# A graph layer and a routed expert layer on one core: a wait in the middle of each early group of gathers

## The chip, the cores and the metric

The program runs on one core of a Trainium2 chip. The metric is the device time of one launch in microseconds (us). The kernel before took 911.51 us, the median of three runs (910.07 to 914.78).

## The reference

The input is x, 128 blocks of 128 tokens with 128 features, and an adjacency matrix of 128 x 128 for each block. A graph layer (adjacency times normalised x, 128 to 512, an RMS norm with SiLU, 512 to 128) is added to x. Then an expert layer chooses 2 of 16 experts for each token by a gate, applies them (128 to 256, ReLU, 256 to 128), adds their weighted results to the token, normalises the sum, and adds that to the token again.

```python
def reference(x, adj, ...):
    x = x + _L0_gnn_ref(_layernorm(x, axis=-1), adj, ...)
    x = x + _L0_ffn_ref(_layernorm(x, axis=-1), ...)
    return x

def _L0_gnn_ref(x, adjacency, epsilon, W1, b1, rms_weight, W2, b2):
    neighbor_sum = jnp.einsum('bnm,bmd->bnd', adjacency, x)
    agg = epsilon * x + neighbor_sum
    h = jnp.einsum('bnd,dh->bnh', agg, W1) + b1
    h = jax.nn.silu(_rmsnorm(h, rms_weight))
    out = jnp.einsum('bnh,hd->bnd', h, W2) + b2
    return out

def _L0_ffn_ref(x, gate_w, gate_b, w1, b1, w2, b2, gamma, beta):
    gate_logits = x @ gate_w + gate_b
    topk_vals, topk_idx = jax.lax.top_k(gate_logits, K)
    topk_w = jax.nn.softmax(topk_vals, axis=-1)
    h = jax.nn.relu(jnp.einsum('bsh,ehf->bsef', x, w1) + b1)
    expert_out = jnp.einsum('bsef,efh->bseh', h, w2) + b2
    sel = jnp.take_along_axis(expert_out, topk_idx[:, :, :, None], axis=2)
    moe = jnp.sum(topk_w[..., None] * sel, axis=2)
    y = x + moe
    mu = jnp.mean(y, axis=-1, keepdims=True)
    var = jnp.var(y, axis=-1, keepdims=True)
    return (y - mu) / jnp.sqrt(var + EPS) * gamma + beta
```

## The kernel before

All arithmetic is in float32. There are 16384 tokens, taken in NG = 32 groups of four blocks (GB = 4), so 512 tokens a group. The work has three stages that overlap at their borders.

**Stage one** runs the graph layer and the gate, one group a step. POOL (GpSimd) ends each step with eight scatters (L510): an indirect DMA of 128 rows for each of the four blocks and two choices (TOPK = 2) puts the normalised token row, with its gate weight, into the list of its expert in `dispatched`. In every second group POOL waits after four scatters (`BURST = 4`, the lines above L510) until these have landed.

**Stage two** works through the lists in tiles of 256 rows. There are NT = 143 tile steps. SyncE (SP) loads a tile's rows (`tin`) and its expert's weights (`wts`) into a ring of six. TensorE transposes the rows (L668), multiplies by the first weights (L679), adds the second bias (L689) and multiplies by the second weights (L694). VectorE copies the transposed rows out (L1235) and weighs the results into `tout` (L1255), which SP stores to `results`. The counter `t_out` counts the tiles for which VectorE has done this.

**Stage three** brings the two results of each token back, group by group. POOL issues eight gathers a group (L532), each an indirect DMA of 128 rows of 128 floats (64 KB), by indices in `place`. They go to a ring of RINGM = 9 buffers, six in `work` and three in `rows`. VectorE adds the two results of each token (`add_up`, L1306) once all eight gathers of the group have landed (`moe_in`), takes the moments (L1020), ScalarE normalises (L868, counter `p_n`), VectorE applies gamma (L1320) and adds the token (L1331), and SP stores the group.

What sets POOL's order in stage three is one queue: groups 0 to 31 in a row, eight gathers each. At the start of a group it may wait for several things. Ahead of group 0, of each group in SEGS and of group ALONE it waits until `t_out` has reached the count of tiles that the group's results need. Every fourth group waits for its indices. From group 9 on a group waits for its buffer (`p_n` of the group nine before). And groups 1 to 23 wait until the group just before has landed in full; from ALONE = 24 on they don't.

VectorE and ScalarE take stage three in one instruction order with stage two. From tile step MIX_FROM = 49 on, four tile steps are written for each group (MIXED = 23 groups, 0 to 22, in this way), with the group's add behind the first of the four. A wait of that add for its gathers holds back the tile steps that are written behind it. The groups from 23 on come after the last tile step.

Of the kernel before, what the change touches and what calls it, by code (L numbers as in the profile page):

```python
# [6 lines left out]
GB = 4  # L7
# [5 lines left out]
TOPK = 2  # L13
# [21 lines left out]
ALONE = MIXED + 1  # L35
RINGM = 9
# [4 lines left out]
BURST = 4  # L41
# [6 lines left out]
def gnn_moe(nc, x, adj_t, eps, w1, b1, rms_w, w2, b2, gate_w, gate_b, w_exp, w2_exp, b2_exp, gamma, beta, out):  # L48
# [9 lines left out]
    with ctx:  # L58
# [6 lines left out]
        def ring_of(name, n):  # L65
            return [sem(f"{name}{k}") for k in range(n)]
# [210 lines left out]
        moe_in = ring_of("moe_in", RINGM)  # L277
# [11 lines left out]
        def count(i, n, per=1, each=RING):  # L289
            return per * n if i is None else i * (per * each) + per * n  # L290

        def has(i, g, n=NG):
            return i is not None or 0 <= g < n

        def pipeline(eng, step, first, lead, turns, last, each=RING):
            for t in range(first, lead):
                step(None, t)
            if turns:
                with eng.Fori(0, turns) as i:
                    for k in range(each):  # L300
                        step(i, lead + k)
            for t in range(lead + turns * each, last):
                step(None, t)
# [7 lines left out]
        def moe_of(g):  # L311
            k = g % RINGM
            part, k = (room, k) if k < ROOM_M else (more_room, k - ROOM_M)
            n = GB * TOPK * D
            return part[:, k * n:(k + 1) * n].rearrange("p (j c d) -> p j c d", j=GB, c=TOPK)
# [21 lines left out]
        def _(sp):  # L337
# [36 lines left out]
            def places_of(entries, at, hi, lo=0):  # L374
                _, got = nc.values_load_multi_w_load_instructions(
                    entries[0:1, bass.ds(at, 1), lo:hi].rearrange("p t q -> p (t q)"),
                    engines=[mybir.EngineType.SP], min_val=0, max_val=E * CAP,
                    skip_runtime_bounds_check_because="the table holds rows of the tile list alone")
                return got
# [31 lines left out]
            for n in range(EARLY):  # L411
                if n >= RING2:
                    sp.wait_ge(t_out, n - RING2 + 1)
                tile_load(n, *places_of(first_table, n, 2))
                if n == EARLY - 3:
                    sp.wait_ge(pad_done, 1)
                    _, starts = nc.values_load_multi_w_load_instructions(
                        pad_row[0:1, 0:E // 2], engines=[mybir.EngineType.SP], min_val=0, max_val=E * CAP)
                if n >= EARLY - 3:
                    for r in starts[3 * (n - EARLY + 3):3 * (n - EARLY + 4)]:  # L420
                        sp.dma_start(pad_rows(r), pad[:]).then_inc(padded, 16)
# [47 lines left out]
        @block.gpsimd  # L469
        def _(pool):  # L470
            nc.gpsimd.memset(ident[:], 0.0).then_inc(ini, 1)
            nc.gpsimd.memset(ln_eps[:], LN_EPS).then_inc(made, 1)
            nc.gpsimd.memset(ln_eps4[:], 4 * LN_EPS).then_inc(made, 1)
            nc.gpsimd.memset(ones_f[:], 1.0).then_inc(made, 1)
            pool.wait_ge(ini, 1)
            nc.gpsimd.affine_select(out=ident[:], in_=ident[:], compare_op=ALU.not_equal, fill=1.0, base=0,
                                    pattern=[[-1, P]], channel_multiplier=1).then_inc(made, 1)
            nc.gpsimd.memset(ones_b[:], 1.0).then_inc(made, 1)

            nc.gpsimd.memset(before[:], 0.0).then_inc(ini2, 1)  # L480
            nc.gpsimd.memset(rows[:], 0.0).then_inc(ini2, 1)
            nc.gpsimd.memset(pad[:], 0.0).then_inc(ini2, 1)
            nc.gpsimd.memset(carry[:, RING - 1], 0.0).then_inc(made2, 1)
            nc.gpsimd.iota(iota_e[:], pattern=[[1, E]], base=0, channel_multiplier=0).then_inc(made2, 1)
            nc.gpsimd.iota(base_i[:], pattern=[[CAP, E]], base=0, channel_multiplier=0).then_inc(made2, 1)
            nc.gpsimd.iota(above_i[:], pattern=[[CAP, E]], base=CAP, channel_multiplier=0).then_inc(made2, 1)
            nc.gpsimd.memset(tout[:], 0.0).then_inc(made2, 1)
            nc.gpsimd.iota(iota_ti[:], pattern=[[P, 2]], base=0, channel_multiplier=1).then_inc(made2, 1)
            pool.wait_ge(ini2, 3)
            nc.gpsimd.affine_select(out=before[:], in_=before[:], compare_op=ALU.is_gt, fill=-1.0, base=0,  # L490
                                    pattern=[[1, P]], channel_multiplier=-1).then_inc(made2, 1)
            for values, full, back in ((cap_t[:], CAP_T, (1 - E) * CAP_T), (jump[:, 1], 1, 1 - E)):
                nc.gpsimd.memset(values[:, :, 0:E - 1], float(full)).then_inc(made2, 1)
                nc.gpsimd.memset(values[:, 0:NS - 1, E - 1:E], float(back)).then_inc(made2, 1)
                nc.gpsimd.memset(values[:, NS - 1:NS, E - 1:E], float(full)).then_inc(made2, 1)
            nc.gpsimd.memset(hot[:], 0.0).then_inc(made2, 1)
            pool.wait_ge(made2, N_MADE2)

            def step(i, t):
                g = t - 3  # L500
                if has(i, g):
                    k = g % RING
                    pool.wait_ge(slot_done, count(i, g + 1))
                    pool.wait_ge(tanh_done, count(i, g + 1))
                    pool.nop(nofuse=True)
                    for n in range(GB * TOPK):
                        if n == BURST and g % 2:
                            pool.wait_ge(scattered[k], count(i, g // RING, 16 * GB * TOPK, 1) + 16 * n)
                            pool.nop(nofuse=True)
                        nc.gpsimd.indirect_dma_start(  # L510
                            dispatched, bass.IndirectOffsetOnAxis(slot_i[:, k, n:n + 1], 0),
                            rows[:, k, n // TOPK, n % TOPK, :], None).then_inc(scattered[k], 16)

            pipeline(pool, step, *P1)

            pool.wait_ge(x1_done, NG)
            pool.wait_ge(first_kept, 16 * RING2)
            pool.wait_ge(need_done, 2)
            _, needs = nc.values_load_multi_w_load_instructions(
                need[0:1, :], engines=[mybir.EngineType.Pool], min_val=FIRST, max_val=NT + LAG)  # L520
            for g in range(NG):
                if g == 0 or g in SEGS or g == ALONE:
                    pool.wait_ge(t_out, needs[len([c for c in SEGS if c <= g or g == ALONE])])
                if g % PG == 0:
                    pool.wait_ge(place_done, g // PG + 1)
                if g >= RINGM:
                    pool.wait_ge(p_n, g - RINGM + 1)
                if 1 <= g < ALONE:
                    pool.wait_ge(moe_in[(g - 1) % RINGM], 16 * GB * TOPK * ((g - 1) // RINGM + 1))
                pool.nop(nofuse=True)  # L530
                for n in range(GB * TOPK):
                    nc.gpsimd.indirect_dma_start(  # L532
                        moe_of(g)[:, n // TOPK, n % TOPK, :], None, results,
                        bass.IndirectOffsetOnAxis(place[:, g, n:n + 1], 0)).then_inc(moe_in[g % RINGM], 16)
# [201 lines left out]
        def _(act):  # L736
# [111 lines left out]
            for t in range(2, 7):  # L848
                tile_step(None, t)
            act.wait_ge(pad_done, 1)  # L850
            _, starts = nc.values_load_multi_w_load_instructions(
                pad_row[0:1, E // 2:E], engines=[mybir.EngineType.Activation], min_val=0, max_val=E * CAP)
            for t in range(7, 11):
# [533 lines left out]
```

## Time and profile before

| | before |
|---|---|
| median of three runs | 911.51 us |
| the profiled execution, whole | 911.51 us |
| its span | 909.6 us |
| TensorE matmul busy | 754.4 us (83%) |
| VectorE busy | 596.7 us (66%) |
| ScalarE busy | 551.5 us (61%) |
| POOL busy | 505.8 us (56%) |
| DMA, mean over the span | 155 GB/s |

The profile is of one execution, and its times count from the start of the span. Busy time of POOL is that of its instructions alone, here nearly all indirect DMAs: what it waits between them is not in it. The idle time in brackets in a timeline is that just before the instruction, and the name behind it is what is thought to have ended it; "issue" means that nothing was found. A gather's bar on POOL is the time in which POOL prepares it. The transfer lands later, and the timeline doesn't show when.

### The profile page before, as it was taken

To read this page: it belongs to the slowest core of one execution; us is meant where nothing else is said; L and a number is where in the kernel's file an instruction comes from. 1 tells how busy PE (TensorE), PEld (TensorE's weight loads), DVE (VectorE), ACT (ScalarE), POOL (GpSimd) and SP (SyncE) were. 2 spreads that over 40 slices of the span, in tenths; PEclk is the share of its full clock that TensorE was granted. 3 is DMA by queue.
4 is the path that set the end of the run, shared out by engine and by line. 5 is a ranking of instruction groups with operands and counts; after the bars stand their busy time and mean duration, and the time that the engine had idled before them with its cause. 6 is when DMAs were issued, how large, how long until landed. Compare 5 with 4: busy or idle time off the path is not lost. (4 is left out here: it accounts for less than half of the span.)

```text
span 909.6 us, 15722 instructions
## 1 busy us (share of the span) xinstructions
PE 754.4 (83%) x3649; PEld 497.3 (55%) x3650; DVE 596.7 (66%) x2164; ACT 551.5 (61%) x1123; POOL 505.8 (56%) x539
## 2 busy tenths in 40 slices
PE   5899999999999979986888999999989999890000
PEld 4455555555555545544566777777767777670000
DVE  3678878888888848773774666676766766553323
ACT  2799999999999969875222233445444454442221
POOL 2006666666666654666600655655565565567774
PEclk9999999999999979997898999999999999995555
DMA  4354444444444420114565777778877777863222
GB/s 148 133 206 150 156 155 156 153 141 147 156 155 158 143 96 31 45 46 119 141 186 150 186 195 193 205 209 218 220 208 217 221 217 216 219 162 97 74 86 78
DMA packets 136677, 140.77 MB, mean 155 GB/s; under 512 B 18323, under 2 KB 112291, under 8 KB 136358
## 3 DMA queue, kind: packets, MB, share of 16 engines
q1 hardware_dynamic: 117750, 102.67, 37.8%
q0 software_dynamic: 16384, 34.11, 13.4%
q10 hardware_dynamic: 2480, 3.34, 1.1%
q14 instruction: 47, 0.39, 0.1%
q8 instruction: 16, 0.26, 0.1%
HBM read 74.57 MB, written 65.49 MB: 154 GB/s over the span
## 5 line engine op out<-in xcount | busy, mean ns | idle before, releaser
L510 POOL DMA_INDIRECT dispatched<-rows,slot_i x256 | 245.7, 960 | 199.3 <-issue 151.2
L532 POOL DMA_INDIRECT work<-results,place x184 | 181.4, 986 | 156.0 <-issue 76.6
L839 ACT ACTIVATE hid<-bank,wts 128x256 f32<-128x256 f32 x286 | 120.0, 471 | 228.4 <-PE bank L679 225.3
L694 PE MATMUL bank<-w_all,hid 128*128 x1144 | 169.3, 292 | 0.0
L1255 DVE SCALAR_TENSOR_TENSOR tout<-bank,gate,tin 128x128 f32<-128x128 f32 x274 | 83.5, 347 | 120.2 <-PE bank L694 116.5
L679 PE MATMUL bank<-tut,wts 128*128 128x256 f32 x572 | 152.8, 391 | 11.0 <-DVE tut L1235 8.3
L694 PEld LDWEIGHTS bank<-w_all,hid 128*128 128x128 f32 x1144 | 141.7, 195 | 17.6 <-issue 0.9
L558 PE MATMUL bank<-agg,w_sb 128*128 128x512 f32 x256 | 124.7, 610 | 0.0
L573 PE MATMUL bank<-work,w_sb 128*128 128x512 f32 x256 | 118.2, 605 | 3.8 <-ACT work L824 3.8
L679 PEld LDWEIGHTS bank<-tut,wts 128*128 128x128 f32 x572 | 100.1, 195 | 21.8 <-DVE tut L1235 9.9
L532 POOL DMA_INDIRECT rows<-results,place x72 | 71.8, 998 | 38.5 <-issue 28.4
L1131 DVE SCALAR_TENSOR_TENSOR work<-bank,b_sb,rms_b 128x512 f32<-128x512 f32 x128 | 87.6, 742 | 7.9 <-PE bank L558 7.5
L573 PEld LDWEIGHTS bank<-work,w_sb 128*128 128x128 f32 x256 | 49.5, 194 | 67.8 <-issue 55.3
L824 ACT ACTIVATE work<-work,rms_sb 128x512 f32<-128x512 f32 x128 | 84.6, 711 | 0.4
L783 ACT ACTIVATE rows<-xs,nb,rs 128x256 f32<-128x256 f32 x128 | 66.2, 591 | 11.0 <-issue 5.0
L558 PEld LDWEIGHTS bank<-agg,w_sb 128*128 128x128 f32 x256 | 46.8, 193 | 46.9 <-issue 46.9
L668 PE MATMUL bank<-ident,tin 128*128 128x128 f32 x286 | 58.4, 287 | 15.3 <-DMA tin<-dispatched 13.8
L1235 DVE COPY tut<-bank 128x256 f32<-128x256 f32 x143 | 59.4, 416 | 10.1 <-PE bank L668 9.8
L800 ACT ACTIVATE xn<-xs,nb,rs 128x128 f32<-128x128 f32 x128 | 52.6, 488 | 4.7 <-DVE nb L1031 4.7
L1020 DVE BATCH_NORM_STATS2 bn<-xs 128x6 f32<-128x256 f32 x128 | 48.4, 420 | 9.6 <-DMA xs<-in_x 6.3
L668 PEld LDWEIGHTS bank<-ident,tin 128*128 128x128 f32 x286 | 33.9, 144 | 23.5 <-DMA tin<-dispatched 18.3
L868 ACT ACTIVATE adj_sb<-work,nb,rs 128x128 f32<-128x128 f32 x92 | 39.4, 485 | 10.8 <-issue 5.7
(190 smaller groups left out, 1005.6 us busy)
## 6 DMA issues: line engine op xcount, KB each, us to landing
tin<-dispatched SPq DMA_DIRECT2D x143, 132.0 KB, 2.8
wts<-in_w_exp SPq DMA_DIRECT2D x143, 129.0 KB
results<-tout SPq DMA_DIRECT2D x26, 704.0 KB, 3.2
results<-tout SPq DMA_DIRECT2D x137, 128.0 KB, 2.2
xs<-in_x SPq DMA_DIRECT2D x32, 256.0 KB, 3.0
adj_sb<-in_adj_t SPq DMA_DIRECT2D x32, 256.0 KB, 3.2
out<-agg SPq DMA_DIRECT2D x32, 256.0 KB, 3.1
dispatched<-rows,slot_i POOLq DMA_INDIRECT x256
```

The lines of the kernel that those rows point to most:

```text
L510: nc.gpsimd.indirect_dma_start(dispatched, bass.IndirectOffsetOnAxis(slot_i[:, k, n:n + 1], 0), rows[:, k, n // TOPK, n % TOPK, :], None). ...
L532: nc.gpsimd.indirect_dma_start(moe_of(g)[:, n // TOPK, n % TOPK, :], None, results, bass.IndirectOffsetOnAxis(place[:, g, n:n + 1], 0)).th ...
L558: nc.tensor.matmul(h_ps[c][:, :], w1_sb[:, c * P:(c + 1) * P], agg[:, t % RING], start=True, stop=True).then_inc(h_done, 1)
L573: last = nc.tensor.matmul(out_ps[:, :], w2_sb[:, c, :], work[:, g % RING, c, :], start=(c == 0), stop=(c == HC - 1))
L668: last = nc.tensor.transpose(tut_ps[n % 2][:, a * P:(a + 1) * P], tin[:, k, a, 0:D], ident[:])
L679: last = nc.tensor.matmul(hid_ps[n % 2][:, c * TILE:(c + 1) * TILE], wts[:, k, c * P:(c + 1) * P], tut[:, n % 2, :], start=True, stop=True)
L694: last = nc.tensor.matmul(exp_ps[n % 2][:, a * D:(a + 1) * D], hid[:, n % 2, c, a * P:(a + 1) * P], w2_all[:, c, bass.ds(e, D)], start=Fal ...
L783: last = nc.scalar.activation(rows[:, k, j, :, 0:D], xs[:, bass.ds(count(i, g, GB) + j, 1), :].broadcast_to([P, TOPK, D]), ACT.Identity, b ...
L824: nc.scalar.activation(z, z, ACT.Silu, scale=rms_sb[:, c:c + 1]).then_inc(s_done, 1)
L839: last = nc.scalar.activation(hid[:, n % 2, c, :], hid_ps[n % 2][:, c * TILE:(c + 1) * TILE], ACT.Relu, bias=wts[:, k, F + c:F + c + 1], s ...
L1131: nc.vector.scalar_tensor_tensor(out=work[:, k, c, :], in0=h_ps[c][:, :], scalar=b1_sb[:, c:c + 1], in1=rms_b[:, k], op0=ALU.add, op1=ALU. ...
L1255: last = nc.vector.scalar_tensor_tensor(out=into[:, k, a, :], in0=exp_ps[n % 2][:, a * D:(a + 1) * D], scalar=gate[:, n % 2, a:a + 1], in1 ...
```

## The change

In groups below ALONE, POOL waits ahead of the fifth gather of a group until the group's first four gathers have landed. The semaphore is the group's own, `moe_in[g % RINGM]`, and the count is 64 above what the earlier uses of that buffer have left. The waits at a group's start stay. Groups 24 to 31 are as before.

```diff
--- before.py
+++ after.py
@@ -529,6 +529,8 @@
                     pool.wait_ge(moe_in[(g - 1) % RINGM], 16 * GB * TOPK * ((g - 1) // RINGM + 1))
                 pool.nop(nofuse=True)
                 for n in range(GB * TOPK):
+                    if g < ALONE and n and n % BURST == 0:
+                        pool.wait_ge(moe_in[g % RINGM], 16 * (GB * TOPK * (g // RINGM) + n))
                     nc.gpsimd.indirect_dma_start(
                         moe_of(g)[:, n // TOPK, n % TOPK, :], None, results,
                         bass.IndirectOffsetOnAxis(place[:, g, n:n + 1], 0)).then_inc(moe_in[g % RINGM], 16)
```

All 256 gathers stay on POOL in their order, and no other engine's instructions change. POOL where stage three starts, before. `place` holds the indices, `work` and `rows` are the buffers, `moe_in0` and so on the landings of one buffer, and x7 stands for seven equal instructions:

```order
L519 TENSOR_LOAD need [waits need_done,first_kept,x1_done]
L519 ISA x22
L532 DMA work<-results,place 128x128 [waits t_out,place_done]
L532 DMA work<-results,place 128x128 x7
L532 DMA work<-results,place 128x128 [waits moe_in0]
L532 DMA work<-results,place 128x128 x7
L532 DMA work<-results,place 128x128 [waits t_out,moe_in1]
L532 DMA work<-results,place 128x128 x7
```

The same place with the change:

```order
L519 TENSOR_LOAD need [waits need_done,first_kept,x1_done]
L519 ISA x22
L534 DMA work<-results,place 128x128 [waits t_out,place_done]
L534 DMA work<-results,place 128x128 x3
L534 DMA work<-results,place 128x128 [waits moe_in0]
L534 DMA work<-results,place 128x128 x3
L534 DMA work<-results,place 128x128 [waits moe_in0]
L534 DMA work<-results,place 128x128 x3
L534 DMA work<-results,place 128x128 [waits moe_in1]
L534 DMA work<-results,place 128x128 x3
```

Each run of eight has become two of four, and the second waits for the first on the same buffer's semaphore.

POOL at the border between groups 22, 23 and 24, before. Group 24 is the first into `rows` here:

```order
L532 DMA work<-results,place 128x128 [waits p_n,moe_in3]
L532 DMA work<-results,place 128x128 x7
L532 DMA work<-results,place 128x128 [waits p_n,moe_in4]
L532 DMA work<-results,place 128x128 x7
L532 DMA rows<-results,place 128x128 [waits p_n,t_out,place_done]
L532 DMA rows<-results,place 128x128 x7
L532 DMA rows<-results,place 128x128 [waits t_out,p_n]
L532 DMA rows<-results,place 128x128 x7
```

And with the change:

```order
L534 DMA work<-results,place 128x128 [waits p_n,moe_in3]
L534 DMA work<-results,place 128x128 x3
L534 DMA work<-results,place 128x128 [waits moe_in4]
L534 DMA work<-results,place 128x128 x3
L534 DMA work<-results,place 128x128 [waits p_n,moe_in4]
L534 DMA work<-results,place 128x128 x3
L534 DMA work<-results,place 128x128 [waits moe_in5]
L534 DMA work<-results,place 128x128 x3
L534 DMA rows<-results,place 128x128 [waits p_n,t_out,place_done]
L534 DMA rows<-results,place 128x128 x7
L534 DMA rows<-results,place 128x128 [waits t_out,p_n]
L534 DMA rows<-results,place 128x128 x7
```

Groups 22 and 23 have the wait in their middle, and group 24 has none: neither in its middle nor for the landing of group 23.

## Rows read from the trace of the kernel before

**Rows 1.** The page's busy tenths, the span in 40 slices: one digit each.

```profile
PE   5899999999999979986888999999989999890000
...
POOL 2006666666666654666600655655565565567774
...
DMA  4354444444444420114565777778877777863222
```

**Rows 2.** The chain of waits, end of the program: start us, us, what.

```profile
822.86 1.13 POOL rows L532
...
899.26 2.50 DMA work<-results,place
...
901.79 0.70 DVE work L1306
...
906.42 0.69 DVE agg L1331
```

**Rows 3.** POOL's timeline: start us, us, engine, line, operation, tiles, count [idle before].

```profile
502.19 0.98 POOL L532 DMA_INDIRECT work<-results,place  x1 [49.78 <-DVE tout L1255]
...
515.46 1.17 POOL L532 DMA_INDIRECT work<-results,place  x1 [2.97 <-DMA work<-results,place]
...
807.50 0.94 POOL L532 DMA_INDIRECT work<-results,place  x1 [3.47 <-issue]
...
817.49 0.94 POOL L532 DMA_INDIRECT rows<-results,place  x1 [0.30 <-issue]
```

**Rows 4.** POOL's timeline, first gathers of four groups behind their gaps.

```profile
580.50 1.20 POOL L532 DMA_INDIRECT rows<-results,place  x1 [2.70 <-issue]
...
620.10 0.94 POOL L532 DMA_INDIRECT work<-results,place  x1 [2.90 <-DMA rows<-results,place]
...
741.05 0.94 POOL L532 DMA_INDIRECT work<-results,place  x1 [3.91 <-DMA rows<-results,place]
...
794.02 0.94 POOL L532 DMA_INDIRECT work<-results,place  x1 [3.89 <-issue]
```

**Rows 5.** Groups by line, POOL, 502 to 817.4 us: busy, mean ns, idle before.

```profile
L532 POOL DMA_INDIRECT work<-results,place x144 | 141.8, 985 | 143.8 <-issue 64.4 <-DVE tout L1255 49.8 <-DMA work<-results,place 22.8
L532 POOL DMA_INDIRECT rows<-results,place x48 | 47.9, 999 | 31.2 <-issue 21.4 <-DMA rows<-results,place 6.3 <-DVE tout L1255 3.5
```

**Rows 6.** VectorE's timeline: the adds of groups 0, 21 and 22.

```profile
572.10 0.68 DVE L1306 TENSOR_TENSOR work<-work 128x512 f32<-128x512 f32 x1
...
793.29 0.69 DVE L1306 TENSOR_TENSOR work<-work 128x512 f32<-128x512 f32 x1 [3.37 <-DMA work<-results,place]
...
806.45 0.69 DVE L1306 TENSOR_TENSOR work<-work 128x512 f32<-128x512 f32 x1 [1.38 <-DMA work<-results,place]
```

**Rows 7.** POOL's timeline in the first stage: a scatter behind a mid-group wait.

```profile
86.60 0.96 POOL L510 DMA_INDIRECT dispatched<-rows,slot_i  x1 [2.08 <-DMA dispatched<-rows,slot_i]
```

**Rows 8.** Busy time by stretch, then granted clock, DMA share and GB/s.

```profile
80.00:380.00 300.00, 291.48 (x1128) 162.12 (x1127) 236.12 (x974) 281.15 (x515) 188.51 (x197) 0.98 0.39 133
502.00:620.00 118.00, 113.26 (x688) 86.83 (x688) 76.37 (x239) 46.81 (x114) 72.29 (x72) 1.00 0.75 200
620.00:741.00 121.00, 114.45 (x698) 87.88 (x697) 84.27 (x271) 58.30 (x150) 71.32 (x72) 1.00 0.80 217
...
830.00:899.00 69.00, 0.00 (x0) 0.00 (x0) 21.90 (x46) 13.62 (x35) 52.81 (x54) 0.50 0.28 82
```

**Rows 9.** TensorE's timeline ahead of and behind the stall at group 21.

```profile
789.21 1.03 PE L679 MATMUL bank<-tut,wts 128*128 128x256 f32 x4
...
794.37 2.08 PE L679 MATMUL bank<-tut,wts 128*128 128x256 f32 x4 [1.96 <-DVE tut L1235]
...
798.99 1.62 PE L679 MATMUL bank<-tut,wts 128*128 128x256 f32 x4
```

**Rows 10.** Busy time by stretch behind that stall; after POOL: clock, DMA share, GB/s.

```profile
794.40:798.40 4.00, 4.00 (x13) 2.95 (x14) 1.68 (x6) 1.79 (x5) 3.09 (x4) 0.50 0.79 203
...
801.00:805.00 4.00, 4.00 (x28) 3.43 (x28) 2.22 (x8) 1.39 (x4) 2.42 (x3) 1.00 0.88 238
```

## The prediction, made before the changed kernel ran

> **What bounds the kernel now.** I read the busy tenths first [rows 1]. TensorE and the DMA engines are full until slice 36 of 40, and then only POOL keeps its seven tenths: the kernel has a tail after its matmuls. The chain of waits [rows 2] says what fills that tail. From 822.86 us to 899.26 us it is one POOL gather behind another, then the landing of the last (2.50), and some 7.4 us of VectorE and ScalarE work on the last group. No tile and no matmul is in it. So the end is set by the moment at which POOL starts the gathers of group 24, plus a fixed tail of 909.6 - 817.49 = 92.1 us.
>
> Next, what sets that moment. POOL's timeline [rows 3] has group 0 starting at 502.19, group 1 at 515.46, group 23 at 807.50 and group 24 at 817.49. Inside a group a gather follows the one ahead after 0.30 us. Between groups (up to 23) POOL stands until all eight gathers of the group before have landed. Those 23 gaps are 2.70 to 3.91 us [rows 4]. The 192 gathers of groups 0 to 23 take 141.8 + 47.9 = 189.7 us [rows 5]. The idle time ahead of them is 143.8 + 31.2 us, of which 49.8 us stand ahead of group 0; of the 125.2 us that are left, 168 ordinary steps of 0.30 to 0.32 take some 52.6, so the 23 gaps take 72.6 us, 3.16 each. 189.7 + 125.2 is the whole 315 us from 502.19 to 817.49: in this stretch POOL waits for nothing but its own landings. **POOL is the bound from 502 us to the end**, although every share of busy time points to TensorE.
>
> The tile side has slack. VectorE's add of a group [rows 6] comes at 572.10 for group 0, 57 us after its gathers have landed at about 515. It stands still first at group 21 (3.37 us before 793.29), then at group 22 (1.38 us before 806.45). So the tile side steps at (789.92 - 572.10) / 21 = 10.4 us a group, POOL at 13.3 (305.31 / 23), and the start of 57 us is used up just at the end.
>
> **What the change adds.** It moves no instruction and removes none. In each of groups 0 to 23, after its fourth gather, POOL waits until four have landed: 24 more waits. Behind the wait stand the other four gathers of the group on POOL's queue, and behind them every later group. VectorE's add waits for them, and so for a while do the tile steps behind that add in VectorE's order. No other work hides the wait, since POOL has none.
>
> The trace has no wait inside a group of gathers. Its nearest rows are two. The gap at a group's end is the same wait (the last gather issued, then its landing) in the same stage: 2.97 at the first and 2.90 at the ninth, mean 2.92 over the first nine, and 3.31 over the fourteen after them (72.6 less 26.3, by 14) [rows 3, 4]. The scatters of the first stage have the very wait of the change, after four of eight: 2.08 us [rows 7]. They go the other way, from the chip's buffers to DRAM, though, and run beside 133 GB/s rather than 200 to 217 [rows 8]. Each new wait takes the place of one step of 0.30 us.
>
> The gap moves with traffic: 2.92 at 200 GB/s, 3.31 at 217 [rows 4, 8]. In the idle tail (82 GB/s) a landing takes 2.50 us from the issue [rows 2]. A gather itself is 0.94 us of that, and POOL goes on some 0.73 us after VectorE starts on a landed group (794.02 against 793.29 [rows 4, 6]), which makes an idle gap of 2.50 - 0.94 + 0.73 = 2.29 us. The change spreads the same bytes over a longer time. A group's step would be eight gathers of 0.99, six steps of 0.31 and two gaps of 2.7, which is 15.2 us. By the shapes in the code it moves four tiles of 132 + 129 + 128 KB (rows, weights, result), eight gathers of 64 KB and a store of 256 KB, 2.38 MB, or about 157 GB/s. That lies between 82 and 200, so I take 2.70 us for the stretch in which the tile side is held back, and 2.92 for the stretch before it.
>
> When is it held back? Group g then lands at 502.2 + 15.6 (g + 1) and its add is due at 572.1 + 10.4 g. They meet between groups 10 and 11, where now they meet at 21.
>
> **The sum.** New waits: 10 x (2.92 - 0.30) + 14 x (2.70 - 0.30) = 26.2 + 33.6 = 59.8 us. Old gaps: the first nine stay, the fourteen others fall from 3.31 to 2.70, so -8.5 us. Start of group 24: +51.3 us. The tail of 92.1 us stays: its 64 gathers have no new wait, and its own start has cover. Group 24 waits for the results of the last tiles as well, and now it starts 0.30 us after group 23's last gather, 11.0 us after the add of group 22 (806.45), so that condition was met by then; with the new wait there are some 13 us between them. 909.6 + 51.3 = 960.9 us of span; around the span lie 1.9 us (911.51 for the profiled execution, which is also the median), so **963 us**.
>
> Two costs on the tile side are put at nothing, for POOL covers them. One is the clock. In the stall at group 21 TensorE stood 1.96 us, and four matmuls of L679 took 2.08 us behind it in place of 1.03 [rows 9]; the granted clock was 0.50 from 794.4 to 798.4, which is 1.2 of 2.4 GHz, and 1.00 again from 801 [rows 10]. The first tile after the stall took 4.62 us (794.37 to 798.99 [rows 9]) where the period of an undisturbed group, 10.4 us, gives 2.6; with part of the next tile I estimate a loss of 2.9 us per stall. About twelve groups would have it, and 10.4 + 2.9 = 13.3 us is still under POOL's 15.2. The other is a gain: loads of tiles that now wait beside a burst of eight may land sooner. It shortens a side that then waits for POOL anyway, so it is worth nothing.
>
> Here a rule of the Trainium skill speaks. "DMA: Bandwidth & Descriptors", section "Rules for kernel authors", advises issuing a DMA early and waiting late, since its fixed setup cost then overlaps; this change waits early, with nothing to overlap. The same page's section "Anatomy of one DMA — SWDGE (gpsimd) path" gives the time of one such DMA as 2.0 us and bytes / 436e3, which for 64 KB is an estimate of 2.15 us, beside the 2.50 of the idle tail here. By it the cost would not depend on how full the queues are, which the trace denies in this stage.
>
> **The rivals.**
> Gaps as large as now (chance 0.17). If the landing is decided by what is queued at that moment and not by the mean traffic, both gaps stay 3.16: 24 x (3.16 - 0.30) = +68.6, **980 us**. For it: the gap ahead of group 22 was 3.89 just as the tile side stood still [rows 4, 6]. Against it: the smaller gaps of the first nine groups.
> Gaps at the idle price (0.13). With 2.29 for all 47: 24 x 1.99 - 23 x 0.87 = 47.8 - 20.0 = +28, **939 us**. For it: DMA share falls in step with the tile side. Against it: 157 GB/s is not 82.
> The clock stays down (0.05). Were TensorE at the lower level throughout the held stretch, a tile takes 4.62 us (794.37 to 798.99), a group 18.5, more than POOL's 15.2, and the tile side becomes the bound for 12 groups: 12 x 3.3 = 40 us more, **1003 us**. Against it: a TensorE with more work than time has no stalls, and the clock came back within 6.6 us of the stall [rows 10].
> The other side: faster (0.02). With four in flight rather than eight, gathers and tile loads would get out of each other's way, and both waits would end as soon as the landing of the tail, 2.50 - 0.94 = 1.56 us after the issue. Then 24 x 1.26 - 23 x 1.60 = 30.2 - 36.8 = -7, **905 us**. It decides below 1.70 us for the 47 waits (47 x = 79.9), less than any gap of the trace, the scatters' too.
> That the change does nothing isn't among them: the order shows a wait on its own group's semaphore in the middle of each. No measurable difference (0.01) would need gaps of 1.6 to 1.8 us.
>
> **How the numbers follow.** My forecast, gaps of 2.5 to 3.0, has 0.62. Its own bounds are 2.5 (+38) and 3.05 (+63.5). The range reaches to the idle price below and past today's gaps above, where 3.25 would give +73: 938 to 984 us, leaving out the clock, the faster case and the edges. About 0.5% (4.6 us) is what a measurement of this kernel can tell from no change. Slower has 0.97, same 0.01, faster 0.02.
>
> **What the profile after would show.** POOL: group 0 still at about 502, every group in two bursts of four with a second gap of 2.5 to 3.1 us in the middle, a step of about 15.3 us, group 24 at about 869, and the same 92 us behind it. VectorE: adds of groups 0 to 9 where they are, then a DMA wait ahead of each from 10 or 11 to 22. TensorE: stalls of some 2 us with a lower granted clock after each, from about 690 us on, and the DMA share down from 0.80 to 0.6 there. My step on traffic is wrong if the gaps after 690 us are not smaller than those before it. The forecast as a whole is wrong if group 24 starts before 845 us, or if something other than landings (a tile result, a buffer) holds POOL at a group's start.

## The result and the profile after

The changed kernel took 956.09 us, the median of three runs (949.24 to 960.18), against 911.51 us before: a ratio of 1.0473 with a 95% interval of 1.0431 to 1.0516. The forecast was 963 us with a range of 938 to 984. The direction, the engine and the place were as forecast. The size of the single wait was not. The new gaps were too high in my sum by 13 us, where the loss was 45.

The profiled execution took 954.74 us with a span of 952.8. Its busy tenths and granted clock, which answer to [rows 1]:

```profile
PE   5999999999999799868879999999887878781000
...
POOL 2006666666666646666004554544555555457774
PEclk9999999999999999978979999999988888886555
DMA  5354444444444401144656777777765656643222
```

POOL has fours and fives where it had fives and sixes. The DMA share falls from seven and eight tenths to five and six from slice 30 on, and TensorE has gaps there. The last four slices are as they were.

POOL's timeline, against [rows 3] and [rows 4]: the first gathers of groups 0, 12, 23 and 24, and the fifth gathers of groups 0, 2, 12 and 23, each with its idle time before.

```profile
505.65 0.98 POOL L534 DMA_INDIRECT work<-results,place  x1 [53.81 <-DVE tout L1257]
...
512.98 0.95 POOL L534 DMA_INDIRECT work<-results,place  x1 [2.58 <-DMA work<-results,place]
...
542.99 0.95 POOL L534 DMA_INDIRECT work<-results,place  x1 [2.49 <-DMA work<-results,place]
...
690.33 0.94 POOL L534 DMA_INDIRECT work<-results,place  x1 [3.50 <-DMA work<-results,place]
...
696.81 0.94 POOL L534 DMA_INDIRECT work<-results,place  x1 [1.78 <-DMA work<-results,place]
...
848.89 0.94 POOL L534 DMA_INDIRECT work<-results,place  x1 [3.27 <-issue]
...
855.37 0.95 POOL L534 DMA_INDIRECT work<-results,place  x1 [1.79 <-DMA work<-results,place]
...
860.38 0.94 POOL L534 DMA_INDIRECT rows<-results,place  x1 [0.30 <-issue]
```

Group 24 starts at 860.38 in place of 817.49, 42.9 us later, and the tail behind it is 952.8 - 860.38 = 92.4 us, where it was 92.1. So the whole loss lies ahead of group 24. The chain of waits ends as it did in [rows 2]:

```profile
942.44 2.56 DMA work<-results,place
...
945.02 0.70 DVE work L1308
```

The groups by line of POOL, 502 to 860.3 us, against [rows 5]:

```profile
L534 POOL DMA_INDIRECT work<-results,place x144 | 138.8, 964 | 179.7 <-DMA work<-results,place 62.1 <-issue 57.7 <-DVE tout L1257 53.8
L534 POOL DMA_INDIRECT rows<-results,place x48 | 47.4, 989 | 42.3 <-issue 20.3 <-DMA rows<-results,place 19.7 <-DMA work<-results,place 2.4
```

Behind group 0's start POOL is idle for 179.7 + 42.3 - 53.8 = 168.2 us, where it was 125.2: +43.0. The 192 gathers take 186.2 us in place of 189.7 (-3.5), and group 0 starts 3.5 us later in this execution, before any new wait. The three make 43.0.

The adds in VectorE's timeline, against [rows 6]: groups 0, 10, 11, 12 and 22.

```profile
572.33 0.68 DVE L1308 TENSOR_TENSOR work<-work 128x512 f32<-128x512 f32 x1
...
675.54 0.69 DVE L1308 TENSOR_TENSOR work<-work 128x512 f32<-128x512 f32 x1
689.49 0.69 DVE L1308 TENSOR_TENSOR work<-work 128x512 f32<-128x512 f32 x1 [4.35 <-DMA work<-results,place]
703.60 0.69 DVE L1308 TENSOR_TENSOR work<-work 128x512 f32<-128x512 f32 x1 [2.61 <-DMA work<-results,place]
...
847.84 0.69 DVE L1308 TENSOR_TENSOR work<-work 128x512 f32<-128x512 f32 x1 [3.69 <-DMA work<-results,place]
```

The tile side runs free up to group 10. Then every add from 11 to 22 waits for its gathers, 12 waits with 43 us together, where before it was two with 4.7 us.

TensorE's timeline at one such stall (group 17), against [rows 9], and the busy time by stretch of 741 to 860 us, against [rows 8] (after POOL: clock, DMA share, GB/s):

```profile
776.79 2.07 PE L681 MATMUL bank<-tut,wts 128*128 128x256 f32 x4 [5.01 <-DVE tut L1237]
...
781.29 1.03 PE L681 MATMUL bank<-tut,wts 128*128 128x256 f32 x4
```

```profile
741.00:860.00 119.00, 95.76 (x502) 73.21 (x502) 54.90 (x182) 41.99 (x108) 63.87 (x67) 0.86 0.59 161
```

One tile after the stall runs at half speed, and the next one is back at 1.03. The stall itself is longer than the 2 us that I had named. The granted clock of the stretch is 0.86 in the mean. The traffic of 161 GB/s is what the forecast worked out (157).

### The profile page after: what moved, and what is told of

It is laid out like the page before. It is cut to its first block and busy times, and to the rows that moved or that the text cites. A ratio compares the mean times of both kernels' runs of the same rounds, so it can differ in the third digit from the quotient of the medians.

```text
span 952.8 us, 15722 instructions
## 1 busy us (share of the span) xinstructions
PE 770.1 (81%) x3649; PEld 510.5 (54%) x3650; DVE 596.9 (63%) x2164; ACT 551.5 (58%) x1123; POOL 503.2 (53%) x539
## 5 line engine op out<-in xcount | busy, mean ns | idle before, releaser
L534 POOL DMA_INDIRECT work<-results,place x184 | 178.6, 970 | 191.9 <-issue 69.9
L681 PE MATMUL bank<-tut,wts 128*128 128x256 f32 x572 | 162.4, 410 | 41.5 <-DVE tut L1237 36.5
L696 PE MATMUL bank<-w_all,hid 128*128 x1144 | 177.7, 302 | 0.0
L696 PEld LDWEIGHTS bank<-w_all,hid 128*128 128x128 f32 x1144 | 149.3, 204 | 18.3 <-issue 2.5
L681 PEld LDWEIGHTS bank<-tut,wts 128*128 128x128 f32 x572 | 105.5, 205 | 55.6 <-DVE tut L1237 40.1
L534 POOL DMA_INDIRECT rows<-results,place x72 | 71.5, 992 | 49.6 <-issue 27.3
L560 PEld LDWEIGHTS bank<-agg,w_sb 128*128 128x128 f32 x256 | 46.8, 193 | 46.9 <-issue 46.9
L1308 DVE TENSOR_TENSOR work<-work 128x512 f32<-128x512 f32 x23 | 15.9, 692 | 64.9 <-DMA work<-results,place 64.9
L1022 DVE BATCH_NORM_STATS2 bn<-xs 128x6 f32<-128x256 f32 x128 | 48.5, 421 | 9.5 <-DMA xs<-in_x 6.2
L670 PEld LDWEIGHTS bank<-ident,tin 128*128 128x128 f32 x286 | 37.1, 150 | 16.1 <-DMA tin<-dispatched 12.5
```

Source lines behind the costliest of these rows:

```text
L534: nc.gpsimd.indirect_dma_start(moe_of(g)[:, n // TOPK, n % TOPK, :], None, results, bass.IndirectOffsetOnAxis(place[:, g, n:n + 1], 0)).th ...
L560: nc.tensor.matmul(h_ps[c][:, :], w1_sb[:, c * P:(c + 1) * P], agg[:, t % RING], start=True, stop=True).then_inc(h_done, 1)
L670: last = nc.tensor.transpose(tut_ps[n % 2][:, a * P:(a + 1) * P], tin[:, k, a, 0:D], ident[:])
L681: last = nc.tensor.matmul(hid_ps[n % 2][:, c * TILE:(c + 1) * TILE], wts[:, k, c * P:(c + 1) * P], tut[:, n % 2, :], start=True, stop=True)
L696: last = nc.tensor.matmul(exp_ps[n % 2][:, a * D:(a + 1) * D], hid[:, n % 2, c, a * P:(a + 1) * P], w2_all[:, c, bass.ds(e, D)], start=Fal ...
```

## The experiments

The means of gaps in this part are taken over the groups named, each gap read like those above, from the end of a gather to the start of the next. The means of one and the same wait differ between profiled executions: the late mid gaps (groups 12 to 23) have a mean of 1.92 us in the changed kernel's and of 2.07 in that of "The wait in the tail too", which has the same instructions up to group 23. Each kernel's time is a median of its own, and its ratio to the kernel before comes from runs on the same chip. "Mid gap" is the gap of a wait inside a group, "end gap" that at a group's start.

### Three waits in a group

```diff
-                    if g < ALONE and n and n % BURST == 0:
+                    if g < ALONE and n and n % 2 == 0:
```

> Three mid-group waits in each of groups 0 to 23 (after 2, 4 and 6 gathers) in place of one. Theory, POOL bound and every wait at full price: a group is 8 gathers of 0.96, four steps of 0.30, three mid gaps and one end gap. If a landing takes longer the more gathers are in flight, two in flight give mid gaps of about 1.9 and with an end gap of 2.8 a step of 17.4 us, group 24 at about 923, 1015 us in all. If the number in flight does not matter, the mid gaps stay at the 2.2 that is their mean with four, a step of 18.3 us, 1037 us. Rival, waits partly hidden behind other work: under 990 us.

Measured: 1039.06 us, ratio 1.1414 (1.1364 to 1.1464). Groups 0 to 23 take 940.69 - 502.96 = 437.7 us, a step of 18.2. The 72 mid gaps have a mean of 2.24 us, the 23 end gaps one of 2.5. There were 48 more waits and 83 us more, 1.7 us for each, net of the end gaps, which fell by 0.5. POOL's waits are all on the path. The 1037 us that a mid gap of 2.2 gives is what came, so fewer gathers between two waits did not make a wait clearly cheaper. In groups 0 to 11 the mid gap was 2.26 in place of 2.59, but in groups 12 to 23 it was 2.22 in place of 1.92.

### The wait in the tail too

```diff
-                    if g < ALONE and n and n % BURST == 0:
+                    if n and n % BURST == 0:
```

> The wait after four gathers also in groups 24 to 31, where the queues are idle and POOL has no end waits. Theory: eight waits at the idle price. By my estimate of 2.29 us a gap, 8 x 1.99 = +16, 972 us; if the idle gap is the 1.8 us seen in the held stretch, +12, 968 us. Rival, the tail has slack behind VectorE or the stores: 956 us, as the changed kernel.

Measured: 965.54 us, ratio 1.0589 (1.0547 to 1.0631). The tail from group 24 on is 965.4 - 858.85 = 106.5 us, 14.1 us longer than the changed kernel's. The eight mid gaps there are 1.82 to 2.24 us, mean 2.13, which gives 8 x 1.83 = 14.6. The tail has no slack. By the medians the cost is 9.4 us, less than both of my figures of 12 and 16. The row of this kernel's tail, 870 to 943 us:

```profile
870.00:943.00 73.00, 0.00 (x0) 0.00 (x0) 16.98 (x36) 11.68 (x30) 47.15 (x49) 0.50 0.21 64
```

At 64 GB/s the gap is 2.13 us, yet in the changed kernel's held stretch, at 161 GB/s, it is 1.92 (2.07 in this execution). So the gap does not follow the mean traffic of a long stretch. What it goes with instead stands under "The wait after the seventh gather".

### The new wait alone, without the waits at the group's start

```diff
-                if 1 <= g < ALONE:
-                    pool.wait_ge(moe_in[(g - 1) % RINGM], 16 * GB * TOPK * ((g - 1) // RINGM + 1))
```

(taken from the changed kernel)

> The change's wait after four gathers stays and the wait for the landing of the group before, at the start of groups 1 to 23, is taken away: 24 waits in place of 47. If the mid gaps are short because four and not eight are in flight, they grow to the 3.1 us of the end gaps, POOL's stretch is 315.3 - 65.8 + 67 = 317 us and the time that of the kernel before, 911 us. If they are short for their position (the tile loads of that moment, or fewer waits at one place), they stay at 2.2 to 2.5, POOL's stretch falls to about 297 us, group 24 then starts when the tile side lets it, at about 806 us, and the time is about 898 us.

Measured: 901.88 us, ratio 0.9889 (0.985 to 0.9929): 1.1% under the kernel before, small but clear of its interval. The mid gaps are 2.59 us in groups 0 to 11 and 2.61 in groups 12 to 23, although eight gathers have been issued since the last wait. POOL takes 812.30 - 506.15 = 306 us to group 24, of which the last 4.25 us are a wait for the tiles:

```profile
L532 POOL DMA_INDIRECT work<-results,place x144 | 141.5, 983 | 137.2 <-DVE tout L1255 52.4 <-DMA work<-results,place 43.8 <-issue 38.1
```

This tells two things. In groups 0 to 11 a wait after four gathers costs 2.3 us whether or not the group's start waits too; in groups 12 to 23 it costs 2.3 here and 1.6 in the changed kernel, where the tile side is held back. And one wait in the middle is cheaper than one at the group's start. The nop at the start is still there, and the gap is 0.30 us all the same: without a wait that holds POOL, it costs nothing that shows.

### No waits for landings at all

```diff
-                if 1 <= g < ALONE:
-                    pool.wait_ge(moe_in[(g - 1) % RINGM], 16 * GB * TOPK * ((g - 1) // RINGM + 1))
```

(taken from the kernel before)

> The kernel before without its waits for landings at the start of groups 1 to 23. Theory: POOL needs 249 us for 24 groups, is done at about 751 us and waits for the last tiles; the tile side is the bound with no stall for a group, its end at about 803 us and the time about 895 us. Rival: with nothing to hold POOL back the gathers crowd the tile loads, TensorE waits for rows more often, and the tile side ends later than in the kernel before: over 911 us.

Measured: 904.4 us, ratio 0.9919 (0.989 to 0.9947). POOL reaches group 24 at about 766 us and stands there for 44.4 us, up to 810.41, since that group waits for the last tiles. The gathers do not crowd out the tile loads. TensorE's waits for tile rows between 502 and 817.4 us, in the kernel before and then in this one (who waited, for what, us in total, times, longest):

```profile
PE bank L668 <- DMA tin<-dispatched: 8.4, 21, 1.2
```

```profile
PE bank L666 <- DMA tin<-dispatched: 6.7, 13, 1.0
```

In the last 44 us of this window no gather ran here. Over 502 to 766 us, where gathers ran in both, the same view has 7.1 us before and 4.2 here. So the waits for landings, old or new, protect nothing that the runs show. POOL is no longer the bound ahead of group 24, but that wait makes the tail start with the tiles' end all the same, and 895 us was 9 us too low.

### Early groups alone, late groups alone

```diff
-                    if g < ALONE and n and n % BURST == 0:
+                    if g < 12 and n and n % BURST == 0:
```

> The wait after four gathers in groups 0 to 11 alone. Theory, POOL is the bound from group 0 on, so an early wait costs as much as a late one: 12 gaps of 2.55 us in place of steps of 0.30 make +27 us, 937 us. Rival, the 57 us by which the gathers lead the adds at the start cover the early waits: 911 us, as the kernel before.

```diff
-                    if g < ALONE and n and n % BURST == 0:
+                    if 12 <= g < ALONE and n and n % BURST == 0:
```

> The wait after four gathers in groups 12 to 23 alone. Theory: 12 waits, dearer (2.55 us a gap) while the tile side still runs freely and cheaper (1.9 us) from the group on at which it is held back, here at about group 16: 12 x 1.9 = +22 us, 932 us; with the early groups' experiment it adds up to the change's own +45. Rival, only late waits count: +45, 956 us.

Measured: 939.0 us for the early groups (1.032, 1.027 to 1.0369) and 934.88 for the late ones (1.0264, 1.0221 to 1.0308). The losses against 911.75 us, the kernel before as measured beside them, are 27.3 and 23.1 us, 50.4 together; the change cost 44.6. Both came within 3 us of what was expected. An early wait costs no less than a late one, though the first add comes 57 us after its gathers. The late half alone had mid gaps of 2.37 us in the mean, not the 1.9 that I had taken: 2.65 in groups 12 to 15, and 2.23 from group 16 on, where the adds waited. In the changed kernel the same twelve have 1.92, which is 12 x 0.45 = 5.4 of the 5.8 us between 50.4 and 44.6. The lead of the buffers is on the tile side; POOL itself never had any.

### A nop behind the new wait

```diff
                         pool.wait_ge(moe_in[g % RINGM], 16 * (GB * TOPK * (g // RINGM) + n))
+                        pool.nop(nofuse=True)
```

> The changed kernel with an unfused nop behind each of the 24 new waits, as the group's start has one. If the mid-group gaps are 0.6 us shorter than the end gaps for want of that nop, they grow to the 3.1 us of those, +14 us, 970 us. If it is for another reason, a nop costs a few ns: 956 us.

Measured: 964.1 us, ratio 1.0586 (1.0538 to 1.0634). The mid gaps grew from 2.59 to 3.03 us in groups 0 to 11 and from 1.92 to 2.50 in groups 12 to 23. Two groups of this kernel in POOL's timeline, start and middle, group 2 and group 19:

```profile
534.37 1.16 POOL L535 DMA_INDIRECT work<-results,place  x1 [2.91 <-issue]
...
542.27 1.23 POOL L535 DMA_INDIRECT work<-results,place  x1 [2.86 <-DMA work<-results,place]
...
797.68 0.94 POOL L535 DMA_INDIRECT work<-results,place  x1 [2.70 <-issue]
...
805.92 0.94 POOL L535 DMA_INDIRECT work<-results,place  x1 [3.33 <-DMA work<-results,place]
```

Start and middle now have about the same size. The new wait of the change has no such nop, and the gap at the group's start, by which I had priced it, has one.

The traces also hold the moment at which each landing was signalled, which no timeline prints, and it splits the gap in two. The first part lasts from the end of the last gather to its landing. It adds up to 47.9 us over the 24 mid gaps of the changed kernel and to 48.1 here, so the landings are alike. The second part lasts from the landing to the start of the next gather. It is 0.26 us in all 24 mid gaps of the changed kernel and 0.76 in all 24 here: **an empty instruction of its own behind a wait that holds POOL costs 0.50 us each time**. At the start of the changed kernel's groups 1 to 23 the second part is 0.75 to 1.07 us.

POOL's stretch is 870.04 - 502.85 = 367.2 us, 12.5 more than the changed kernel's 354.7, and 24 x 0.50 is 12.0. By the medians the time rose by 8.0 us only, less than the 14 expected. Where the other 4 us went I can't say; the changed kernel's own three runs span 11 us.

### The wait after the seventh gather

```diff
-                    if g < ALONE and n and n % BURST == 0:
+                    if g < ALONE and n == 7:
```

> The changed kernel with its mid-group wait after the seventh gather in place of the fourth, so that one gather alone stands ahead of each end wait. If gaps grow with the number of gathers since the last wait, the end gap falls from 3.1 to under 2.5 us and the mid gap rises from 2.5 to 3. If the end gap is long for its place in the program (four kinds of waits and the first access of a new group), it stays at 2.8 to 3.1, the mid gap stays under it, and the time is 956 to 962 us.

Measured: 957.52 us, ratio 1.0506 (1.0456 to 1.0557). The mid gaps are 2.59 and 2.58 us in the two halves. With the wait after the fourth gather they were 2.59 and 1.92, so the cheap waits of the held stretch depend on the moment: they came some 5 us after POOL had gone on to the group, and a wait near the group's end mostly doesn't get that price. Group 19, its start and its eighth gather:

```profile
792.89 0.94 POOL L534 DMA_INDIRECT work<-results,place  x1 [2.93 <-issue]
...
804.39 0.94 POOL L534 DMA_INDIRECT work<-results,place  x1 [2.56 <-DMA work<-results,place]
```

What differs at that moment is the load. Busy time by stretch over single gaps (after POOL: clock, DMA share, GB/s), first the mid gaps of groups 12 and 17 in the changed kernel:

```profile
695.02:696.81 1.79, 1.79 (x8) 1.22 (x7) 1.62 (x5) 0.18 (x1) 0.01 (x1) 0.77 0.19 50
...
766.53:769.11 2.58, 2.58 (x19) 2.08 (x18) 1.62 (x5) 0.84 (x2) 0.00 (x1) 1.00 0.84 238
```

Then group 19's gap of this kernel, and group 25's of the kernel with the wait in the tail:

```profile
801.83:804.39 2.56, 2.56 (x19) 2.04 (x17) 0.68 (x3) 1.20 (x4) 0.01 (x1) 1.00 0.75 196
```

```profile
875.80:877.99 2.19, 0.00 (x0) 0.00 (x0) 0.00 (x0) 0.99 (x3) 0.01 (x1) 0.50 0.44 150
```

In the changed kernel ten of the twelve late mid gaps are 1.71 to 1.90 us, at a DMA share of 0.15 to 0.56 in the gap itself. The two long ones, 2.38 and 2.58, have 0.80 and 0.84, and the early ones 0.68 to 0.83. Of the late gaps here eleven have 0.72 to 0.86 and are 2.25 us and longer; the one at 0.33 is 1.74. So the length goes with the DMA load at the moment of the wait, which the mean of 119 us had hidden. That is read from the traces; no run set the load by itself. In the tail the gap of group 24 (0.12) is 1.82 us and those of 25 to 30 (0.44 to 0.46) are 2.11 to 2.24, some 0.3 us longer than gaps of like share in the held stretch; that difference stays open.

The end gap fell from 3.07 and 2.92 to 2.76 and 2.70. The number of gathers ahead counts for 0.2 to 0.3 us at most, not for the 0.5 and more of the rival: the kernel with the wait in the tail, with four gathers ahead of each wait, had 2.91 and 2.74, so a good part of it is the spread between executions.

### More work on the tile side

```diff
                 nc.vector.tensor_tensor(both[:, :, 0, :], both[:, :, 0, :], both[:, :, 1, :], ALU.add)\
                     .then_inc(p_sum, 1)
+                if g < MIXED:
+                    for k in range(RING):
+                        nc.vector.tensor_copy(rms_b[:, k], o_t[:])
```

In the changed kernel:

> The changed kernel with three copies of 128 x 512 on VectorE behind the add of each of groups 0 to 22, 1 to 2 us a group that the tile steps behind them must wait for. Theory: from group 10 or 11 on the tile side waits for gathers anyway, and before that it has its lead, so the time stays at 956 us. Rival: with its stalls and the lower clock behind them the tile side has no slack left in the changed kernel, and the time rises by most of 23 x 1 to 2 us, to 975 to 1000 us.

In the kernel before:

> The same three copies in the kernel before. Theory: there the tile side is only just ahead of POOL at the end, so 23 x 1 to 2 us use up that and more: the stalls at groups 21 and 22 go (about 10 us with the clock behind them), the rest shows, 925 to 945 us. Rival, POOL alone sets the time in that kernel too: 911 us.

Measured: 960.33 us in the changed kernel (1.0552, 1.0506 to 1.0598, is beside the change's own 1.0431 to 1.0516, so at most a few us more), and 914.52 us in the kernel before (1.0032, 1.001 to 1.0054). The copies took 25.7 us there:

```profile
L1310 DVE COPY rms_b<-o_t 128x512 f32<-128x512 f32 x69 | 25.7, 429 | 0.0
```

In the kernel before I had expected 14 us or more and got 3.5. VectorE fits 25.7 us of copies into its own idle time: its adds of groups 0 to 20 step by 10.41 us a group there, and by 10.39 without the copies. So this pair did not load the tile side as a whole. Whether the clock's loss behind the stalls is covered in full is not settled by it.

### Without group 24's wait for the last tile

```diff
-                if g == 0 or g in SEGS or g == ALONE:
-                    pool.wait_ge(t_out, needs[len([c for c in SEGS if c <= g or g == ALONE])])
+                if g == 0 or g in SEGS:
+                    pool.wait_ge(t_out, needs[len([c for c in SEGS if c <= g])])
...
-                if 1 <= g < ALONE:
-                    pool.wait_ge(moe_in[(g - 1) % RINGM], 16 * GB * TOPK * ((g - 1) // RINGM + 1))
```

> The kernel before without the waits for the group before, and without group 24's wait for the last tile: a group waits only for the tiles that its segment of the list needs, and for its buffer. Theory: groups 24 to 28 are gathered beside the last tiles, and only groups 29 to 31 (24 gathers, 31 us) stand behind the last tile at about 812 us, then the last group's 10 us: 855 us. Rival, buffers come free too late (the ring holds nine groups, and group 28 needs that of group 19): groups 26 on stand behind the last tiles, 62 us, about 885 us.

Measured: **863.31 us**, ratio 0.949 (0.9446 to 0.9534), against a kernel before of 911.03. POOL's timeline, the first two gathers of group 21 and the first of group 25:

```profile
731.48 0.95 POOL L530 DMA_INDIRECT work<-results,place  x1 [9.11 <-DVE tout L1253]
733.37 1.12 POOL L530 DMA_INDIRECT work<-results,place  x1 [0.94 <-issue]
...
775.79 0.95 POOL L530 DMA_INDIRECT rows<-results,place  x1 [3.09 <-DVE tout L1253]
```

Group 24 starts at 762.83 and group 29 at 816.82, so five groups are gathered beside the tiles, and three stand behind them. From the run without waits for landings (904.4 us) this differs in the wait for the last tile alone: 41 us. It beats both kernels, and the time is 8 us over what I had worked out.

### Fewer nops at the group's start

```diff
-                pool.nop(nofuse=True)
+                if g == 0 or g in SEGS or g >= ALONE:
+                    pool.nop(nofuse=True)
```

> The changed kernel without the unfused nop at the start of those 15 of groups 1 to 23 that wait for no count of tiles. By what the nop in mid-group cost (0.44 to 0.58 us a wait), the end gaps of these groups fall to 2.6, and the time by 15 x 0.5, to 949 us. Rival: the start of a group is long for its other waits, and the time stays at 956 us.

Measured: 949.14 us, ratio 1.0436 (1.0386 to 1.0485), which overlaps the change's 1.0431 to 1.0516. The end gaps of the 15 groups without the nop have a mean of 2.77 us, where they had 2.96, and 2.88 in the kernel with the wait in the tail: by the gaps alone a gain of 0.1 to 0.2 us each, hardly more than the spread. The times of the landings tell more. In groups 1, 3, 5 and 7 the next gather starts 0.26 us after the landing, where it was 0.76. In the other eleven it still starts 0.76 to 0.79 us after it. Group 8 waits for its indices besides, and the groups from 10 on for their buffer, and the trace shows an instruction of its own for what the gather does not wait for itself. So four nops of fifteen were worth 0.50 us each, 2.0 us in all, and in the other groups a second wait costs what the nop did. The median is the 949 us expected, but POOL's stretch, 854.13 - 501.23 = 352.9 us against 354.7, is only 1.8 us shorter, and the rest of the difference lies ahead of group 0. That the number came out as I had said is luck.

## Why the prediction was right, and where it was not

**POOL as the bound from 502 us on: shown.** 48 further waits cost 83 us, and early waits cost no less than late ones. Each of the 23 group starts follows its last landing by 0.75 to 1.07 us, before and with the change, so neither a tile result nor a buffer ever held POOL there. TensorE's busy tenths of nine were no evidence for a bound. The idle time of POOL ahead of its gathers was.

**The tail of 92 us stays: shown.** It was 92.4, and eight waits put into it lengthened it by 14.1.

**The tile side held back from group 10 or 11: shown.** The first wait of an add is that of group 11, at 689.49.

**The price of the new wait: too high.** This is the term that missed. The sum took 10 x 2.92 + 14 x 2.70 = 67.0 us for the 24 mid gaps. They were 31.1 us in groups 0 to 11 (2.59 each) and 23.0 in groups 12 to 23 (1.92 each), 54.1 us: less the steps of 0.30, +46.9 in place of +59.8. The reason is one instruction. I took the end gap for the same wait, but a nop of its own stands behind the wait there and none behind the new one, and that is 24 x 0.50 = 12.0 of the 13 us. With the nop put in, the mid gaps add up to 66.3 us.

My other two prices held the same 0.50 us. The 0.73 us by which POOL goes on after VectorE [rows 4, 6] is that of a group's start; behind the new wait it is 0.26 after the landing. And the scatters of stage one [rows 7] do not have "the very wait of the change", as I wrote: the kernel has a nop behind their wait as well. From their landing to the next scatter 0.74 us pass, and their landing takes some 1.3 us, where the gathers' takes 2.33 and 1.66. Their 2.08 us was nearer to the 2.26 that came than my 2.8 was, but for no reason that bears on the case.

The landings came to the sum that I had put in: 67.0 less 24 x 0.77 is 48.5 us, and 47.9 was measured. That is in part luck, since the early ones were longer (2.33 in place of 2.15) and the late ones shorter (1.66 in place of 1.93).

**The old gaps: too much relief.** I took -8.5 us. The end gaps were 3.07 in groups 1 to 11, where they had been 2.99, and 2.92 in groups 12 to 23 in place of 3.32: -3.8 us in all. So in the held stretch the end gaps are 2.92, where I had 2.70 for every gap. The direction of the step on traffic held in that stretch. Its rule, by the mean traffic of the stretch, did not: the gaps of the tail (2.13 at 64 GB/s) are longer than the mid gaps at 161 GB/s. The load in the gap itself orders most of them. The "idle price" of 2.29 us was no lower bound.

**What else moved.** The 192 gathers were 3.5 us shorter, and group 0 started 3.5 us later. 46.9 - 3.8 - 3.5 + 3.5 is 43.1, and 42.9 was measured. The late start is nothing of the change: over the profiled runs group 0 starts anywhere from 501 to 509 us.

**The clock: as forecast.** TensorE had a lower clock behind ten of the twelve stalls, 0.86 in the mean of the stretch, and POOL's step of (848.89 - 690.33) / 11 = 14.4 us still set the pace: every add from 11 on waited, and no group start of POOL waited for the tile side. The rival in which the clock stays down fell with that. How much more the tile side could have lost before it showed was not measured.

**The rivals.** "Gaps as large as now" (980 us) and "gaps at the idle price" (939) lie on either side of the 956 us that came. The first had a right premise and a wrong price: a landing goes with the load at its own moment, but its 3.16 us held the nop, and in the late groups the load at the new waits was mostly lower. The faster case needed waits under 1.70 us; the least mean was 1.92. The Trainium skill's advice to wait late ("DMA: Bandwidth & Descriptors", section "Rules for kernel authors") pointed the right way. The one price per transfer that the same page of the Trainium skill gives in "Anatomy of one DMA — SWDGE (gpsimd) path", by my estimate 2.15 us, did not describe the waits: in the changed kernel 2.40 to 3.85 us passed from the start of the fourth gather to its landing, for the same 64 KB. I put the gain of tile loads at nothing. TensorE's waits for tile rows fell from 8.4 to 3.3 us, and the end came later all the same.

## What to carry to other kernels

A queue that waits for each landing before it issues more pays the whole landing each time, some 2 us here, and where that queue is the bound, every such wait shows in full, the first as much as the last. Look for the bound in the engine whose idle time is all waits for its own work, not in the busiest. Before a gap is taken as the price of another wait, look in the code for what else stands at either place. Before a wait is kept as a throttle, ask what it protects: here the kernel without any of these was slightly faster (0.8%), and taking away the wait for the last tile as well gave 5.1%, since gathers of the tail then ran beside the last tiles.

## What the runs showed that I had not expected

- A nop of its own on POOL between a wait that holds it and an indirect DMA costs 0.50 us (0.76 in place of 0.26 from landing to gather, in all 24 cases). A second wait at the same place costs as much, and where POOL isn't held neither shows.
- The wait for the landing of four gathers of 64 KB is no constant, and the mean traffic of a long stretch doesn't tell its length: 1.71 to 1.90 us at a DMA share of 0.15 to 0.56 in the gap itself, 2.38 and 2.58 at 0.80 and 0.84, in the same stretch of 161 GB/s.
- Gathers issued back to back, one in 1.3 us, did not slow the tile loads beside them: from 502 to 766 us TensorE waited 4.2 us for tile rows, against 7.1 with waits between the groups.
